# Attention and a 4-bit feed-forward block: the causal cut moves from a mask product to GpSimd, the weighting of values into column halves, the code table to five ScalarE passes and a clamp

### Which function is being tuned?

```python
# x: (8, 256, 512); 32 heads of 16
q = (x @ Wq.T + bq) ...; k = ...; v = ...               # per head
scores = where(causal, einsum('bhqd,bhkd->bhqk', q, k) / sqrt(16), -inf)
out = einsum('bhqk,bhkd->bhqd', softmax(scores), v) @ Wo.T + bo
x = layernorm(x + out)
# feed-forward: 4-bit codes, one scale per block of 64; M = 1792
Wg, Wu, Wd = [(NF4_CODE[q].reshape(-1, 64) * absmax[:, None]).reshape(shape) for each]
x = layernorm(x + (silu(x @ Wg.T) * (x @ Wu.T)) @ Wd.T)
```

### What was edited?

The product with `mask_k` that cut the scores is gone; the exponentials are taken of all scores, and GpSimd's `affine_select` sets those above the diagonal to zero, one call per pair, and `weigh` waits for it. `weigh` writes the two heads of a pair into column halves 0 to 63 and 64 to 127 of the array, with a 64-column stationary tile each. The copies of the sums and the normalising products go in four pieces of 32 partitions instead of two of 64. The code table needs five Prelu passes (four in one chain, one in the other) and one more VectorE pass, a clamp. The DMA issues that spread the maxima move from ScalarE's queue to GpSimd's, the transposes of the maxima use other banks and come at other places, the placing matrix is filled by 6 copies instead of 24, the memset of `v` is smaller, split, and waits for these copies, and the counts in `FILLS` for ScalarE and VectorE are new.

```diff
-OGROUP = 4
-VW = P + HD
+OGROUP = 2
+VW = P // 2 + HD
...
-ACT_STEPS = [("bend", chain, i) for i in range(BENT) for chain in (1, 0)]
-DVE_STEPS = [("join",), ("scale",)]
+DVE_STEPS = [("clamp",), ("join",), ("scale",)]
+ACT_STEPS = [(0, 0), (1, 0), (0, 1), (0, 2), (0, 3)]
...
+        if kind == "clamp":
+            dve.wait_ge(self.bent[0], len(BENDS[0]) * (u + 1))
+            self.nc.vector.tensor_scalar(aside, aside, HIGH, LOW, ALU.min, ALU.max).then_inc(self.clamped, 1)
+        elif kind == "join":
+            dve.wait_ge(self.bent[1], len(BENDS[1]) * (u + 1))
+            dve.wait_ge(self.clamped, u + 1)
+            self.nc.vector.scalar_tensor_tensor(weights, weights, FLOOR, aside, ALU.max,
+                                                ALU.subtract).then_inc(self.joined, 1)
...
-    'act': [0, 0, 0, 0, 0, 0, 0, 2, 0, 1, 0, 2, 0, 2, 0, 2, 0, 9, 0, 0, 0, 1, 0, 1, 1, 0, 0, 1, 1, 1, 0, 0, 1, 1, 0,
-         0, 1, 2, 9, 1, 0, 2, 4, 4, 4, 4, 4, 4, 4, 4, 4, 4, 3, 0, 0],
-    'dve': [0, 0, 0, 0, 0, 0, 0, 0, 0, 0, 0, 0, 0, 0, 0, 0, 0, 0, 0, 0, 0, 1, 0, 0, 0, 0, 1, 0, 0, 1, 0, 0, 0, 0, 3,
-         1, 1, 0, 2, 0, 2, 0, 2, 2, 0, 2, 2, 0, 2, 2, 0, 2, 2, 0, 0, 0, 0],
+    'act': [0, 0, 0, 0, 0, 0, 0, 2, 0, 2, 0, 2, 0, 1, 0, 1, 3, 4, 0, 0, 0, 0, 1, 3, 0, 0, 0, 0, 1, 0, 0, 0, 0, 1, 0,
+         0, 0, 2, 7, 0, 0, 2, 4, 4, 4, 4, 4, 4, 4, 4, 4, 2, 0, 0, 0],
+    'dve': [0, 0, 0, 0, 0, 0, 0, 0, 0, 0, 0, 0, 0, 0, 0, 0, 0, 1, 0, 0, 0, 0, 0, 0, 0, 0, 1, 0, 0, 1, 0, 0, 0, 0, 6,
+         2, 1, 0, 1, 0, 5, 0, 2, 3, 1, 3, 3, 2, 3, 1, 3, 3, 0, 0, 0, 0, 0],
...
-            nc.gpsimd.memset(v[:], 0.0).then_inc(ones_set, 1)
-            pool.wait_ge(ones_set, 1)
+            pool.wait_ge(place_done, 6)
+            for t in range(QT):
+                for a in range(2):
+                    nc.gpsimd.memset(v[:, t, a], 0.0).then_inc(ones_set, 1)
+            pool.wait_ge(ones_set, 2 * QT)
...
+            spread_maxima(0)
+            for g in range(PAIRS):
+                if g == 2:
+                    spread_maxima(1)
+                pool.wait_ge(exp_done, g + 1)
+                diagonal = pt[:, g % SCORES].rearrange("p e (b n) -> p (e b) n", n=L)[:, :, 0:P]
+                nc.gpsimd.affine_select(out=diagonal, in_=diagonal, compare_op=ALU.is_ge, fill=0.0, base=0,
+                                        pattern=[[0, 4], [1, P]], channel_multiplier=-1).then_inc(cut_done, 1)
...
-                    to, other = slice(64 * a, 64 * a + 64), slice(64 - 64 * a, 128 - 64 * a)
-                    done = nc.scalar.activation(sums[to, f % 2], ps_o[f % 2][other, L * a:L * (a + 1)], ACT.Copy)
+                    for e in range(2):
+                        to, other = 64 * e + 32 * a, 64 * e + 32 - 32 * a
+                        done = nc.scalar.activation(sums[to:to + 32, f % 2],
+                                                    ps_o[f % 2][other:other + 32, L * a:L * (a + 1)], ACT.Copy)
...
-                    for g in range(PAIRS // KT):
-                        nc.vector.tensor_copy(place[:, w, part, g, :, c], features_of[:, g]).then_inc(place_done, 1)
+                    nc.vector.tensor_copy(place[:, w, part, :, :, c], features).then_inc(place_done, 1)
...
-                for e in range(2):
-                    a, c = divmod(2 * i + e, OGROUP)
-                    for keys in range(2):
-                        done = nc.tensor.matmul(ps_o[f % 2][:, L * a + P * keys:L * (a + 1)], v[:, keys, f, a, P * c:P * (c + 1)],
-                                                pt[:, g % SCORES, e, L * keys:L + P * keys], start=c == 0 and keys == 0,
-                                                stop=c == OGROUP - 1 and keys == 1)
+                a, c = divmod(i, OGROUP)
+                for keys in range(2):
+                    for e in range(2):
+                        done = nc.tensor.matmul(ps_o[f % 2][64 * e:64 * e + 64, L * a + P * keys:L * (a + 1)],
+                                                v[:, keys, a, 2 * f + e, 64 * c:64 * c + 64],
+                                                pt[:, g % SCORES, e, L * keys:L + P * keys],
+                                                start=c == 0 and keys == 0, stop=c == OGROUP - 1 and keys == 1)
...
-            turn_maxima(0)
             for t, gs in zip((1, 0), MAXES_BESIDE_VALUES):
                 project_values(t)
                 for g in gs:
                     measure_scores(g)
+                if t:
+                    turn_maxima(0)
             for g in range(PAIRS):
-                if g == 2:
-                    turn_maxima(1)
                 score(g)
+                if g == 0:
+                    turn_maxima(1)
```

More of the change, by code:

```diff
@@ L34 @@
 EPS = 1e-5
[L39 to L44, removed]
+BENDS = (((1.0, -3.623000860214233, -1.5524663925170898), (1.0, -8.011879920959473, 1.194050669670105),
+          (1.0, 2.389882087707520, 1.0564296245574951), (1.0, 3.340425491333008, 0.07293721288442612)),
+         ((1.785808563232422, -12.519354820251465, 0.38981902599334717),))
+LOW, HIGH = -0.23634162545204163, 7.847691535949707
+FLOOR, SHIFT, NORM = -3.618070363998413, 0.025875419378280640, 0.15513598918914795
 TILE = 3 * D
@@ L68, in __init__ @@
         self.bent = [sem(f"bent{chain}") for chain in range(2)]
+        self.clamped = sem("clamped")
         self.joined, self.scaled, self.down_done = sem("joined"), sem("scaled"), sem("down_done")
@@ L93, in load, with act_step @@
                      row).then_inc(self.scales_loaded[u % SCALES], 16)
-    def act_step(self, act, u, kind, chain, i):
+    def act_step(self, act, u, chain, i):
         weights, aside = self.tiles.whole(u), self.aside[:, u % ASIDE]
-        to = aside if chain else weights
+        to = weights if chain else aside
         if i == 0:
             act.wait_ge(self.loaded[u], 16)
-            if chain and u >= ASIDE:
+            if chain == 0 and u >= ASIDE:
                 act.wait_ge(self.joined, u - ASIDE + 1)
@@ L103, in act_step @@
         else:
-            act.wait_ge(self.bent[chain], BENT * u + i)
+            act.wait_ge(self.bent[chain], len(BENDS[chain]) * u + i)
             source = to
@@ L110, in dve_step @@
     def dve_step(self, dve, u, kind):
[L111 to L116, removed]
+        weights, aside = self.tiles.whole(u), self.aside[:, u % ASIDE]
+        if kind == "clamp":
[6 more added lines that the diff above has]
+                                                ALU.subtract).then_inc(self.joined, 1)
         else:
@@ L176, in build @@
         mask_q = sb("mask_q", [P, 2, P], BF16)
-        mask_k = sb("mask_k", [P, 2, P], BF16)
         warm = sb("warm", [P, P], BF16)
@@ L184, in build @@
         wo = sb("wo", [P, KT, D], F32)
-        v = sb("v", [P, QT, KT, 2, OGROUP * VW], F32)
+        v = sb("v", [P, QT, 2, 2 * KT, OGROUP * VW], F32)
         red = sb("red", [P, PAIRS, 2, 3], F32)
@@ L190, in build @@
         max_rows = sb("max_rows", [QT * HALF * 2, 2, P], F32R)
-        pt = sb("pt", [P, SCORES, 2, CAUSAL], F32)
+        pt = sb("pt", [P, SCORES, 2, 2 * L], F32)
         stats = sb("stats", [P, 2 * QT, 6], F32)
@@ L242, in build @@
         max_loaded = [sem(f"max_loaded{half}") for half in range(2)]
+        cut_done = sem("cut_done")
         st_done, exp_done, pv_done, sums_copied = sem("st_done"), sem("exp_done"), sem("pv_done"), sem("sums_copied")
@@ L262, in values_of @@
             start = OGROUP * HD * (1 - a if ones else a)
-            return v[:, :, :, a].rearrange("p t f (c n) -> p t f c n", c=OGROUP)[:, :, :, :, start:start + HD]
+            return v[:, :, a].rearrange("p t g (c n) -> p t g c n", c=OGROUP)[:, :, :, :, start:start + HD]
         def max_scores(g):
@@ L315, in _ @@
             nc.gpsimd.memset(mask_q[:], 0.0).then_inc(pool_set, 1)
-            nc.gpsimd.memset(mask_k[:], 0.0).then_inc(pool_set, 1)
             for n, value in enumerate((EPS, -0.5)):
                 nc.gpsimd.memset(consts[:, n:n + 1], value).then_inc(pool_set, 1)
-            pool.wait_ge(pool_set, 5)
+            pool.wait_ge(pool_set, 4)
             nc.gpsimd.affine_select(out=ident[:], in_=ident[:], compare_op=ALU.not_equal, fill=1.0, base=0,
@@ L342, in root, with spread_maxima @@
                 nc.gpsimd.tensor_tensor(rs[:, 1, n:n + 1], rs[:, 0, n:n + 1], consts[:, 1:2], ALU.pow).then_inc(rs_done, 1)
+            def spread_maxima(half):
+                pool.wait_ge(rows_copied, half + 1)
+                pool.wait_ge(reduced, HALF * (half + 1))
+                for e in range(2):
+                    row = stack_q[64 * e + 3 * HD:64 * e + 3 * HD + 1, HALF * half:HALF * (half + 1)]
+                    for t in range(QT):
+                        first = (2 * t + e) * HALF
+                        pool.dma_start(row[:, :, t * P:(t + 1) * P].bitcast(F32),
+                                       max_rows[first:first + HALF, half].bitcast(F32)).then_inc(max_loaded[half], 16)
+            spread_maxima(0)
[6 more added lines that the diff above has]
```

(77 more changed lines are left out.)

2 lines of the change are left out of this document (removed).

### What does the profiler show before the change?

How to read it: one execution, slowest core, us unless ns; L and a number is a source line. 1 busy time by engine, 2 the same in 40 slices (tenths; PEclk the granted TensorE clock), 3 DMA queues, 4 the chain that set the end, 5 groups by cost and what they waited for, 6 DMA issues and landing times.

```text
span 203.3 us, 2322 instructions; the slowest of 8 cores (201.0 to 203.3 us)
## 1 busy us (share of the span) xinstructions
PE 184.0 (91%) x876; PEld 134.4 (66%) x876; DVE 111.3 (55%) x148; ACT 148.5 (73%) x145; POOL 17.4 (9%) x30
## 2 busy tenths in 40 slices
PE   7849999998639999999959999999999999999970
PEld 7538878743418888885648866677666777667720
DVE  7973677985950353754995073525525370716054
ACT  3022869939946899989998999999999999980000
POOL 8940000000040000000030000000000000000011
PEclk9988999999856999999997888888888888888887
DMA  4999999400299999583087828794877516000002
GB/s 102 235 290 319 318 189 189 119 6 0 75 270 177 196 197 210 125 175 134 0 155 176 197 94 172 157 271 42 224 152 224 126 31 155 0 3 2 0 0 103
DMA packets 7963, 28.50 MB, mean 140 GB/s; under 512 B 1104, under 2 KB 3216, under 8 KB 7696
## 3 DMA queue, kind: packets, MB, share of 16 engines
q1 hardware_dynamic: 7824, 28.32, 58.7%
q10 hardware_dynamic: 128, 0.03, 0.1%
HBM read 27.79 MB, written 0.52 MB: 139 GB/s over the span
## 4 chain that ended last, share of the span: by engine, by line
PE 68%; ACT 17%; DVE 7%; issue 4%; ACTq 3%; POOLq 0%; POOL 0%
PE ps_s L569 29%; PE ps_o L733 14%; PE ps_o L679 9%; ACT aside L107 7%; PE ps_x L586 6%; DVE place L516 5%; ACT w_rest L107 4%; ACT w_first L107 4%; PE ps_o L602 3%; PE ps_s L626 3%; ACTq L392 3%; PE ps_s L630 3%; DVE place L509 1%; PE ps_x L626 1%; PE ps_x L630 1%
## 5 line engine op out<-in xcount | busy, mean ns | idle before, releaser
L107 ACT ACTIVATE w_rest<-w_rest 128x1536 f32<-128x1536 f32 (+1 forms) x33 | 48.7, 1475 | 0.0
L569 PE MATMUL ps_s<-xt,w_rest 128*128 128x256 f32 x176 | 48.1, 436 | 0.0
L569 PEld LDWEIGHTS ps_s<-xt,w_rest 128*128 128x128 f32 x176 | 39.2, 222 | 12.8 <-issue 6.7
L107 ACT ACTIVATE aside<-aside 128x1536 f32<-128x1536 f32 x28 | 41.3, 1473 | 0.0
L553 DVE TENSOR_TENSOR hid<-ps_s,silu_g 128x256 f32<-128x256 f32 x14 | 5.9, 425 | 41.4 <-PE ps_s L569 41.4
L679 PE MATMUL ps_o<-pt,v 128*128 128x128 f32 (+1 forms) x128 | 24.9, 342 | 2.2 <-ACT pt L412 2.2
L115 DVE SCALAR_TENSOR_TENSOR w_rest<-aside,w_rest 128x1536 f32<-128x1536 f32 x11 | 19.3, 1754 | 12.0 <-ACT w_rest L107 12.0
L733 PE MATMUL ps_o<-w_rest,hid 128*128 128x512 f32 x44 | 24.8, 699 | 0.0
L679 PEld LDWEIGHTS ps_o<-pt,v 128*128 128x128 f32 x128 | 21.7, 202 | 4.8 <-ACT pt L412 2.7
L120 DVE SCALAR_TENSOR_TENSOR w_rest<-w_rest,scales 128x1536 f32<-128x1536 f32 x11 | 19.3, 1758 | 0.4
L107 ACT ACTIVATE aside<-w_rest 128x1536 f32<-128x1536 int32 x11 | 16.2, 1473 | 1.8 <-DMA w_rest<-q_codes 1.8
(11 more groups left out here) (76 smaller groups left out, 230.8 us busy)
## 6 DMA issues: line engine op xcount, KB each, us to landing
scales<-absmax SPq DMA_DIRECT2D x28, 384.0 KB, 6.7
w_rest<-q_codes SPq DMA_DIRECT2D x11, 768.0 KB, 8.2
w_first<-q_codes SPq DMA_DIRECT2D x3, 768.0 KB, 17.9
wv<-w_t SPq DMA_DIRECT2D x1, 1024.0 KB, 14.2
wo<-w_t SPq DMA_DIRECT2D x1, 1024.0 KB, 23.4
wq<-w_t SPq DMA_DIRECT2D x1, 768.0 KB, 8.5
wk<-w_t SPq DMA_DIRECT2D x1, 768.0 KB, 10.9
x_in<-x_t SPq DMA_DIRECT2D x2, 256.0 KB, 3.8
```

What stands on the lines that cost most here:

```text
L107: self.nc.scalar.activation(to, source, ACT.Prelu, bias=bias, scale=scale, alpha=slope).then_inc(self.bent[chain], 1)
L569: done = nc.tensor.matmul(out, left, right, start=n == 0, stop=n == len(parts) - 1)
```

### How long did it take before?

| what | before |
|---|---|
| time, median of 3 runs | 205.61 us (205.52 to 205.70) |
| the profiled execution: its time, its span | 205.08 us, 203.3 us |
| TensorE (PE) busy | 184.0 us (91%) |
| ScalarE (ACT) busy | 148.5 us (73%) |
| VectorE (DVE) busy | 111.3 us (55%) |
| GpSimd (POOL) busy | 17.4 us (9%) |
| chain that ended last, by engine | PE 68%, ACT 17%, DVE 7% |
| 33 + 28 + 11 + 9 Prelu passes, mean of one | about 1.47 us |
| 109 to 197 us, the feed-forward stage | PE busy 87.59 of 88.00 us, granted clock 0.81 from 120 us on |

### Did it help?

Run time went down by 5.2%.

The changed kernel takes 194.87 us (median of 4 runs, 194.18 to 195.68) against 205.66 us before; the ratio is 0.948, with a 95% interval of 0.942 to 0.954, so 10.8 us less. Each median is over all executions; in some of them the cores of one die ran at another granted clock than those of the other, and the ratios and intervals leave these out. In the profiled execution (194.25 us) the slowest core has a span of 192.5 us, where it was 203.3 us.

What follows compares the result with a forecast made beforehand. Four stretches matter, only the last bound by TensorE alone; gains of 3 + 4 + 4 + 2, less about 2 for new waits, make 11 us, so 194.5 us, range 188 to 202.

Steps and rivals of the forecast that it cites:

- The start: Before the remaining projections: six copies with the memset behind them let TensorE go on at about 10.5 instead of 13.3 us; about 3 us.
- From there to the first exponential: Ahead of the head loop: fewer passes and moved DMA issues give about 3 us, one VectorE join less about 1 us.
- the DMA issues' move: Before the first exponential: four issues (2.62 us) leave ScalarE for GpSimd; with fewer passes this gives about 3 us.
- one VectorE join less: Before the head loop: one join less on VectorE ahead of the values gives about 1 us.
- The loop: Head loop: cheaper pairs on TensorE give 3 to 5 us less, entered in the sum as 4 us.
- about 1.65 us a pair: Head loop: a pair falls from 2.01 us, limited also by ScalarE, GpSimd's select and the scales VectorE needs.
- new waits: Deduction of about 2 us from the summed gains, for waits the change itself brings.
- What takes time back: Head loop: GpSimd's four DMA issues before the third pair, longer copies of the sums, and TensorE no longer filling the loop.
- its slower end: Head loop: exponentials' detour over GpSimd and lower clock stretch pairs beyond 2.8 us, late scales hold VectorE; 209 us, slower 0.11.
- Behind the loop: After the head loop: seven passes instead of nine and one VectorE step instead of two give about 2 us.
- The feed-forward stage: Last stretch: stays as it is, TensorE busy 87.6 of 88 us; the extra clamp fits beside 6.3 us a tile.

### Why was the prediction right in its time, and which of its terms were not?

The forecast was 194.5 us and 194.87 us were measured. The main cause of the gain is where the weight table's passes stand among ScalarE's and VectorE's other work. With the old passes and counts put back, the rest of the change took 205.6 us, as long as the kernel before; the same six passes at the new places took 197.55 us; five passes with the clamp 194.87 us. So 8.0 us come with the places and 2.7 us with the pass that is left out (7.4 and 3.2 us by the ratios). The places of both engines moved together, and how the 8 us divide between ScalarE and VectorE is not shown. The passes and counts alone, in the kernel before, gave 6.5 us; the attention's change gave nothing without them and the other 4.4 us with them.

Below, a stretch of time is the difference of the medians over the eight cores ("the median core") unless a core is named.

- The start, foreseen at 3 us from copies and a memset that no longer stand in each other's way: the copies end at 4.2 us instead of 12.7, and the projection weights limit the gain, as was foreseen. TensorE goes on at 11.1 us on the median core instead of 13.3, where 10.5 was forecast, and no earlier than before on the slowest. The median core keeps 2.2 us of it at the last projection of q and k. Right in kind, a little too large.
- From there to the first exponential 4 us were foreseen, from fewer passes, the DMA issues' move and one VectorE join less; the median core won 6.0 us. This is the term that was mis-sized, for lack of one part: the places. With the old passes at their old places ScalarE idled 4.28 us ahead of the first copy of the row maxima and then ran nine passes between the two copies; with the same passes at the new places four of them stood in that idle time, and the median first exponential came at 51.3 us instead of 55.3. The DMA issues were over-weighed: with them back on ScalarE the exponential came 3.8 us later, but the loop ran 2.5 us shorter, and the kernel took 195.8 us, about 1 us more and within the noise.
- The loop, foreseen at 4 us from "about 1.65 us a pair", less about 2 for new waits, became 2.3 us shorter on the median core. The net is right, but both of its terms were too small. The weighting fell from 1.31 to 0.80 us and the mask product's 0.33 us went, 13 us in sum at the full clock where about 6 were assumed; yet with both put back in place of GpSimd's selects, and 2.0 us a pair on TensorE again, the kernel took 195.59 us, 0.7 us more (1.6 by the ratios, and within the noise). On the median core the loop was then 3.4 us longer and the stretch behind it 1.5 us shorter. Against what the shorter pairs save stand new waits: TensorE waits 4.8 to 7.4 us on each core for the selects, none of it with the old pair, and the granted clock from 58 to 64 us is 0.50 to 0.75 on seven of eight cores, 1.00 on all with the old pair. The loop had become one of GpSimd's selects, ScalarE's passes and late weight data, with gaps on TensorE; on the slowest core ScalarE was busy 33.4 of the 34 us from 64 to 98 us. The weighting was not put back without the mask product, so how the parts share in this is not shown.
- What takes time back was partly listed. The sums now go in four copies (1.53 us instead of 0.77) and the products with their inverses in four pieces (1.72 us instead of 0.86): 1.6 us for the last heads, which answers to the 1.5 us behind the loop. GpSimd's four issues hold the third pair for 2.5 us. And the lower granted clock, which the prediction named only for its slower end, came in part: 0.50 from 52 to 64 us on the slowest core, where the weighting takes 1.55 us.
- Not foreseen was that the cores would drift apart. Two lines of the waits of the core that ended at 192.5 us (engine, output, what it waited for, then total us, times and the longest):

```profile
DVE w_first L126 <- DMA scales<-absmax: 3.8, 1, 3.8
...
ACT aside L110 <- DMA w_rest<-q_codes: 2.2, 1, 2.2
```

And of the core of the same execution that ended at 187.1 us:

```profile
DVE w_first L126 <- DMA scales<-absmax: 0.3, 1, 0.3
```

The loop begins earlier, and where a core's data land later than it needs them, it pays. Of the 5.4 us between these two cores 2.3 lie ahead of the first exponential, where the slower one waited 2.1 us for its weights of k, 2.1 in the loop and 1.0 behind the first gate product. The next slowest cores (192.0 and 191.9 us) lost theirs mainly in the loop: there TensorE waited 4.7 and 1.7 us for the second half of the maxima, which GpSimd now sends between its selects; with the issues back on ScalarE no core waited for them. The slowest core sets the time, so of the median core's 13 us the kernel shows 10.8. That these late loads are what splits the cores is read from the waits; no run changed the loads themselves, so it stays an argument.

- Behind the loop 2 us were foreseen, from seven passes instead of nine, and 1.8 measured; with the old passes at the new places, nine of them there, the stretch took 16.6 us as before the change instead of 14.8. The feed-forward stage was held to stay as it is: 93.9 and 93.2 us from the first gate product to the end, with the clamp beside it. Right.

That the total came out within 0.4 us is luck: the median core won 2 us more than was forecast, 1.2 us of it ahead of the first exponential and 0.7 in the feed-forward stage, and the slowest core lost 2.2 us to the median one.

### What carries over to other kernels?

Where an engine's side work is put between its urgent work by fixed counts, look for idle time just ahead of a burst of that work: passes at better places gave 8 us here, more than any removed arithmetic. Before crediting shorter work on the busiest engine, ask which of its neighbours would keep that pace; here a pair became 0.8 us shorter on TensorE, 13 us in sum at the full clock, and about 1 us of it reached the kernel's time, against waits for GpSimd's selects and a granted clock of 0.50 where the longer pairs had 1.00. A part that is worth nothing alone can still be worth 4 us beside another, so undo parts one at a time in both directions.

### What did the runs show of the hardware?

Two products with 64-column stationary tiles in different column halves ran partly side by side, in fp32: 0.80 us against 1.31 us for the same columns in sum, both at a granted clock of 1.00, a factor of 1.6. The Trainium skill, "TensorEngine Tiling (Array Packing)", Key Properties and Theoretical Speedup, says that tiles work independently and that a small dimension of up to 64 gives up to a factor of 2. The trace agrees with the first and stays below the second.

GpSimd's select on 128 by 512 and VectorE's passes over the weights (128 by 1536) held each other up. The group of selects on the slowest core after, with the shortest, median and longest duration in ns:

```profile
L365 POOL TENSOR_SCALAR_AFFINE_SELECT pt<-pt x16: 625/635/2146, 53.8 to 82.9; 128x512 f32<-128x512 f32 x16
```

And the timeline of both engines at the loop's beginning on the same core:

```profile
53.13 1.76 DVE L121 SCALAR_TENSOR_TENSOR w_first<-w_first,aside 128x1536 f32<-128x1536 f32 x1
53.76 3.73 POOL L365 TENSOR_SCALAR_AFFINE_SELECT pt<-pt 128x512 f32<-128x512 f32 x2 [6.91 <-ACT pt L429]
...
54.93 2.07 DVE L126 SCALAR_TENSOR_TENSOR w_first<-w_first,scales 128x1536 f32<-128x1536 f32 x1
...
56.92 1.38 DVE L117 TENSOR_SCALAR aside<-aside 128x1536 f32<-128x1536 f32 x1
```

A select takes 0.64 us by itself and up to 2.15 us beside a VectorE pass; the passes with two inputs stretch from 1.76 to 2.07 us and the clamp from 0.96 to 1.38 us. Not every VectorE operation does this: beside the reciprocal from 70.05 to 71.80 us two selects took 1.33 us together. The Trainium skill, "SBUF — State Buffer", section on the two separate sides, says that whichever starts first, a GpSimd operation or a VectorE operation in a 2-port mode or with two SBUF inputs, gets the port pair that both engines share for its whole instruction, and the other blocks. A select that is longer by 1.5 us and ends at 57.49 us, 0.5 us after the pass beside it, agrees with that.

Small DMAs can wait long behind large ones: the second half of the maxima, four transfers of 4 KB issued by GpSimd, make a step of 11.6 us in the chain of waits of the changed kernel with the old passes and counts, and one of 13.1 us with the old passes at the new places; the DMA share was 1.04 in both stretches. The median over all eight such transfers was 5.8 us in either.
